# Three batches' output projection inside attention's last group, and the scan's Silu built from a tanh

## The chip, the cores and the metric

The kernel runs on one core of a Trainium2 chip. The metric is device time in microseconds: the median of three runs before the change is 1331.07 us (1330.6 to 1331.22). The engines are named as the profile names them: PE (TensorE matmul) and PEld (its weight loads), DVE (VectorE), ACT (ScalarE), POOL (GpSimd) and SP (SyncE, which here only issues DMAs).

## The reference

Four tokens-by-features layers on x of shape 4 x 1024 x 128, each added to x after a layernorm:

```python
x = x + mamba(layernorm(x))      # in-projection, causal conv of 4 taps, silu, selective scan, gate, out-projection
x = x + ffn(layernorm(x))        # shared expert + top 2 of 12 experts
x = x + attention(layernorm(x))  # 16 heads of 8, causal, out-projection out @ out_w.T + out_b
x = x + ffn(layernorm(x))        # the same weights again
```

What the change touches is the conv's `silu(conv(xBC) + b)` in the first layer, the attention's out-projection, and the layernorm of the last layer.

## The kernel before

All engines run their own instruction streams; a wait is a semaphore compared with a constant or with a count of the loop. Each layer is one or two blocks, and at the end of a block the engines meet.

**The scan** (`mamba_scan`, L237 to L756). The sequence is cut into 8 chunks of 128 tokens; a chunk has four steps, one for each batch (b = 0 to 3), and an item of the conv is one of the four feature chunks m of 128 rows, with all four batches beside each other (128 x 512). In step (n, b) the engines run, each in this order: PE the front of the next unit (transposes and C.B product, L410 to L411), the in-projection of the item seven ahead (L399), the back of the unit before (L431 to L435), the next unit's decays (L419, L420), and output transposes and projections of older units (L449, L454); ACT `tokens_first` (L511), `pre_copy` (L494, L496), the exponential of the decays (L517), the copy of the output transpose (L522), the squares (L531) and the projection's copy (L543); DVE three conv taps (L598) with `scores` (L608), `from_state`, `output` and `next_state` between them; POOL `gated` of the unit two before (L704, L708) and then `scaled` of the current unit (L720). PE's back of a unit waits for POOL's `scaled` of that unit. After ACT's step b = 1, `silu` takes the conv results of the next chunk from `acc` through four Silu activations of 128 x 512 into `xs` (L499 to L504); the next chunk's front waits for these. A table of ScalarE's functions is loaded ahead of the first Silu and again ahead of the next exponential.

**Ahead of the scan** the same functions run once for chunk 0, among the softplus, the cumulated sums (whose parts go out to memory and come back as `seg_t` and `seg_i`) and the clearing of tiles on POOL. Half of chunk 0's `seg_t` loads are issued by POOL, the others by SP.

**Attention** (`attn_groups`, L1786 to L2241) runs 16 groups of four heads, four groups for each batch, 18 steps a group. In a step PE computes two banks of scores (L2046), one set of score blocks for the row maxima of a later group (L2020, L2028), and one or two parts of the weighted sum (L2086); ACT takes each bank through an exponential (L2157), which runs at most three banks behind PE; DVE reduces the maxima (L2201) and twice a group normalises a half into `sh.comb` (L2212 to L2221); POOL masks. In the last group there are no maxima left.

**The route block of the last layer** (`ffn_route`, tag `f2`, L788 to L1240) projects the attention's result (PE transposes L930, ACT copies L1033, PE product L938, DVE addition L1104) in four rounds of two steps of four tiles, takes the moments (L1113, `merge_moments`), normalises on ACT (L1047), transposes on PE (L946), copies on ACT (L1052), and computes the router's logits on PE (L954); SP stores the normalised rows (L897). DVE then chooses the experts (`choose`, L1131 to L1148), first for 24 tiles, then for 8; PE counts (L1002, L1005), and DVE goes on at L1183 once the counts are there.

Of the kernel before, what the change touches and what calls it, by code (L numbers as in the profile page):

```python
# [17 lines left out]
P = 128  # L18
# [218 lines left out]
def mamba_scan(nc, sh, args):  # L237
    X, hT, zs = sh.X, sh.hT, sh.zs
    with ExitStack() as ctx:
# [39 lines left out]
        far_ready = sem("far_ready")  # L279
# [3 lines left out]
        hist_clear = sem("hist_clear")  # L283
        first_tap = sem("first_tap")
        xs_ready = sem("xs_ready")
        seg_signs = sem("seg_signs")
# [4 lines left out]
        seg_first = sem("seg_first")  # L291
# [80 lines left out]
        FIRST_IN = (LOADS_T // 2 + 1) * 16  # L372

        @block.sync
        def _(sp):
            sp.dma_start(seg_t[:].rearrange("r s b h t -> r (s b) (h t)"),
                         args["seg_signs"].unsqueeze(1).broadcast_to([SEG_ROWS, 2 * NB, SSM_HEADS * P])).then_inc(seg_signs, 16)
            sp.wait_ge(seg_step, 7)
            sp.dma_start(sh.cum_dram, parts[:].rearrange("p q x t -> p (q x t)")).then_inc(parts_out, 16)
            sp.wait_ge(seg_signs, 16)  # L380
            sp.wait_ge(far_ready, 3)
            sp.wait_ge(parts_out, 16)
            for n in range(CHUNKS):
                if n >= 2:
                    sp.wait_ge(decay_psum, (n - 1) * NB)
                for h in range(SSM_HEADS if n else SSM_HEADS // 2):
                    for q in range(2):
                        load_t(sp, n, h, q, seg_in)
                load_i(sp, n, seg_in)
                sp.wait_ge(seg_in, FIRST_IN + n * CHUNK_LOADS * 16)  # L390

        @block.tensor
        def _(pe):
# [8 lines left out]
            def front(unit):  # L402
                n, b, s = unit
                q, k = index(unit), b % 2
                if b == 0:
                    pe.wait_ge(xs_ready, (n + 1) * CONV_CHUNKS)
# [7 lines left out]
            def decays(unit):  # L414
                n, b, s = unit
                if b == 0:
                    pe.wait_ge(seg_in, n * (CHUNK_LOADS * 16) + FIRST_IN)
# [58 lines left out]
            pe.wait_ge(far_ready, 2)  # L476
            pe.wait_ge(cum_exp, 3)
            pe.wait_ge(seg_first, LOADS_T // 2 * 16)
# [7 lines left out]
        def _(act):  # L486
            def pre_copy(item):
# [3 lines left out]
                if odd:  # L491
                    act.wait_ge(hist_clear, 1)
                    nc.scalar.copy(pre[:, m, :, 0:HIST], pX[m % 2][:, :, P - HIST:])
# [51 lines left out]
            def step(unit):  # L545
                n, b, s = unit
                for stage, d in ((tokens_first, FRONT_AHEAD), (pre_copy, ITEMS_AHEAD), (decays, DECAY_AHEAD),
# [3 lines left out]
                if b == 1 and known(n, 0, CHUNKS - 1):  # L551
                    silu(n + 1, 1 - s)

            dtx = sh.dtx[:].rearrange("p t h -> p (t h)")
            pre_copy((0, 0, 0))
# [5 lines left out]
            pre_copy((0, 1, 0))  # L561
            act.wait_ge(sp_dve, 2)
# [5 lines left out]
            silu(0, 0)  # L568
            pre_copy((1, 0, 1))
            for k, dst in enumerate((sh.exp_cum[:], sh.coef[:, :, 1, :], sh.exp_last[:])):  # L570
# [11 lines left out]
        def _(dve):  # L582
            def tap(k):
                def stage(item):
# [10 lines left out]
                    if k == HIST:  # L595
                        dve.wait_ge(xs_ready, less(j, CONV_CHUNKS - 1))
# [41 lines left out]
            def step(unit):  # L638
                item = ITEMS_AHEAD - 1

# [12 lines left out]
            dve.wait_ge(hist_clear, 1)  # L653
# [25 lines left out]
            taps(3)  # L679
            for m in range(2):  # L680
                nc.vector.tensor_scalar(Wn[:, m, :], sh.W_outT[:, m, :], sh.norm_w[:, m:m + 1], None,
                                        ALU.mult).then_inc(wn_ready, 1)
            taps(4)
            dve.wait_ge(cum_exp, 3)
# [12 lines left out]
        def _(pool):  # L697
# [25 lines left out]
            def step(unit):  # L723
                for stage, d in ((gated, -GATED), (scaled, 0)):
# [3 lines left out]
            nc.gpsimd.memset(pre[:, :, :, 0:HIST], 0.0).then_inc(hist_clear, 1)  # L728
            nc.gpsimd.tensor_copy(sh.ident_bf[:], sh.ident[:]).then_inc(far_ready, 1)
            nc.gpsimd.tensor_scalar(far[:], sh.gt[:], -FAR, None, ALU.mult).then_inc(far_ready, 1)  # L730
            nc.gpsimd.memset(seg_i[:], 1.0).then_inc(far_ready, 1)
            nc.gpsimd.memset(H[:], 0.0).then_inc(h_ready, NB)
            pool.wait_ge(sp_dve, 10)
# [15 lines left out]
            pool.wait_ge(seg_signs, 16)  # L749
            pool.wait_ge(parts_out, 16)  # L750
            for h in range(SSM_HEADS // 2, SSM_HEADS):
                for q in range(2):
                    load_t(pool, 0, h, q, seg_first)
# [34 lines left out]
def ffn_route(nc, sh, args, tag):  # L788

    X = sh.X  # L790
    with ExitStack() as ctx:
        sb, ps, _ = alloc(nc, ctx, f"{tag}r")
        sem = sh.ffn_sem("route")
        stats = sb("stats", [P, TILES, 6])
# [82 lines left out]

        def both(stage, q):

            for n in range(ROUND * q, ROUND * (q + 1)):  # L880
                stage(n)

# [39 lines left out]
        def _(pe):  # L922
            def comb_transpose(n):

                if n >= 2:
                    pe.wait_ge(comb_ready, n - 1)
# [6 lines left out]
            def residual(n):  # L933
                pe.wait_ge(comb_ready, n + 1)
                if n >= 2:
                    pe.wait_ge(res_added, (n - 1) * RES_ADDS)
# [27 lines left out]
            for q in range(ROUNDS):  # L964
                both(h_transpose, q)
                both(logits, q)
                if AFTER_ATTENTION and q + 2 < ROUNDS:
                    both(residual, q + 2)
                if AFTER_ATTENTION and q + 3 < ROUNDS:
                    both(comb_transpose, q + 3)  # L970
# [57 lines left out]
        def _(act):  # L1028
            def comb_copy(n):
                act.wait_ge(comb_psum, n + 1)  # L1030
                if n >= 2:
                    act.wait_ge(res_psum, n - 1)
# [1407 lines left out]
```

## Time and profile before

| | us |
|---|---|
| median of the three runs | 1331.07 |
| the profiled execution | 1329.93 |
| its span, first to last instruction | 1328.1 |
| scan, L399 of the first chunk to the block's end | 37 to 215 |
| the first route block's front | 218.8 to 256 |
| attention's groups (last group from about 1001.0) | to 1025.2 |
| the last route block's front, to L1183 | 1025.2 to 1064.0 |
| the last layer's experts and sums | 1098 to 1328.1 |

Busy shares over the whole span: PE 84%, DVE 73%, ACT 65%, POOL 41%. An average hides stages with different limits, so a change is read from its own stage. The column PEclk of a view is the granted clock of TensorE as a share of 2.4 GHz: 1.00 is that level, 0.50 is 1.2 GHz.

### The profile page before, as it was taken

The page shows a single profiled execution, that of the slowest core. Times are in us where ns is not written, and L with a number is a line of the kernel's source. Part 1 is how long each engine was busy: PE and PEld are TensorE (multiplying, and loading weights), DVE is VectorE, ACT ScalarE, POOL GpSimd, SP SyncE. Part 2 cuts the span into 40 slices and gives each one's busy share as a digit, 9 for nine tenths or more (in the row PEclk, how much of TensorE's full clock was granted, in tenths as well). Part 3 has the DMA queues.
Part 4 walks back from the last instruction along what each step waited for, and adds up shares of the span by engine and source line. Part 5 has one row for each costly group of instructions (what it writes and reads, how often), then busy time and mean ns, then how long its engine had stood idle before and what let it go on. Part 6 is the DMA issues. An engine that isn't in the chain of part 4 may idle for free. (4 is left out here: it accounts for less than half of the span.)

```text
span 1328.1 us, 34211 instructions
## 1 busy us (share of the span) xinstructions
PE 1113.3 (84%) x9718; PEld 780.7 (59%) x9719; DVE 972.0 (73%) x2252; ACT 862.0 (65%) x2057; POOL 542.1 (41%) x628
## 2 busy tenths in 40 slices
PE   5699995869999974557998998989999878999991
PEld 4367674659999972322333333333333748999991
DVE  5688875876666656669997997979980795666666
ACT  4788885436666644432886887878887735666660
POOL 0356662056777761121221222221322046777771
PEclk9799996679999996665998999989999798999995
DMA  4000001601111114841112111211200341111117
GB/s 120 22 5 2 3 3 40 252 21 46 51 50 51 50 55 137 252 157 26 28 39 42 28 28 39 40 28 29 51 4 26 127 153 39 51 51 51 49 52 197
DMA packets 83431, 82.91 MB, mean 62 GB/s; under 512 B 17802, under 2 KB 68118, under 8 KB 83322
## 3 DMA queue, kind: packets, MB, share of 16 engines
q1 hardware_dynamic: 68730, 57.90, 15.5%
q0 software_dynamic: 10368, 21.53, 5.6%
q10 hardware_dynamic: 4224, 2.10, 0.5%
q8 instruction: 60, 0.98, 0.3%
q14 instruction: 49, 0.40, 0.1%
HBM read 51.99 MB, written 29.43 MB: 61 GB/s over the span
## 5 line engine op out<-in xcount | busy, mean ns | idle before, releaser
L2201 DVE TENSOR_REDUCE ag_cand<-ag_pM 128x8 f32<-128x1024 f32 (+2 forms) x288 | 339.1, 1220 | 33.9 <-PE ag_pM L2020 20.3
L2157 ACT ACTIVATE ag_Pt<-ag_pS 128x512 f32<-128x512 f32 x576 | 309.3, 601 | 83.6 <-PE ag_pS L2046 77.7
L2046 PE MATMUL ag_pS<-a_q,a_k 51*128 51x512 bf16 (+3 forms) x768 | 188.5, 337 | 11.8 <-issue 10.7
L2020 PE MATMUL ag_pM<-a_k,a_q 48*128 48x128 bf16 (+3 forms) x1152 | 174.1, 291 | 16.0 <-DVE ag_cand L2201 10.5
L2086 PE MATMUL ag_pO<-ag_Pt,a_vg 128*32 128x256 f32 (+2 forms) x2304 | 180.3, 396 | 0.4 <-POOL ag_Pt L1975 0.4
L784 POOL DMA_INDIRECT f_xg<-h_rows,f_source x152 | 149.3, 982 | 62.4 <-issue 36.6
L1975 POOL TENSOR_SCALAR_AFFINE_SELECT ag_Pt<-ag_Pt 128x512 f32<-128x512 f32 (+1 forms) x96 | 75.7, 789 | 230.2 <-ACT ag_Pt L2157 229.0
L2046 PEld LDWEIGHTS ag_pS<-a_q,a_k 51*128 51x128 bf16 x768 | 56.7, 95 | 140.3 <-ACT ag_Pt L2157 113.1
L1478 DVE SCALAR_TENSOR_TENSOR f2e_act_r<-f2e_pA,f2e_w,f2e_gl 128x128 f32<-128x128 f32 x228 | 66.0, 345 | 33.1 <-ACT f2e_gl L1432 31.6
L1478 DVE SCALAR_TENSOR_TENSOR f1e_act_r<-f1e_pA,f1e_w,f1e_gl 128x128 f32<-128x128 f32 x228 | 66.0, 345 | 31.1 <-ACT f1e_gl L1432 31.1
L1344 POOL DMA_INDIRECT results<-f2e_yb,f_row x76 | 75.6, 995 | 31.7 <-issue 21.7
L2020 PEld LDWEIGHTS ag_pM<-a_k,a_q 48*128 48x128 bf16 x1152 | 65.3, 98 | 39.2 <-DVE ag_cand L2201 29.3
L1344 POOL DMA_INDIRECT results<-f1e_yb,f_row x76 | 75.5, 994 | 31.3 <-issue 22.2
L2086 PEld LDWEIGHTS ag_pO<-ag_Pt,a_vg 128*32 128x32 f32 x2304 | 48.6, 109 | 66.1 <-issue 42.0
L1393 PE MATMUL f1e_pY<-f_We,f1e_act_r 128*128 x456 | 65.2, 279 | 4.3 <-DVE f1e_yb L1487 2.8
L1393 PE MATMUL f2e_pY<-f_We,f2e_act_r 128*128 x456 | 65.2, 279 | 4.0 <-issue 2.1
L1432 ACT ACTIVATE f2e_gl<-f2e_pG,f2e_w 128x128 f32<-128x128 f32 x228 | 66.7, 362 | 1.7 <-PE f2e_pG L1366 1.5
L1432 ACT ACTIVATE f1e_gl<-f1e_pG,f1e_w 128x128 f32<-128x128 f32 x228 | 66.7, 362 | 1.6 <-PE f1e_pG L1366 1.5
L1366 PE MATMUL f2e_pG<-f2e_xT,f2e_w 128*128 128x128 f32 x456 | 64.8, 279 | 0.0
L1458 DVE COPY f1e_w<-f_W 128x518 f32 x76 | 37.3, 490 | 37.1 <-PE f1e_pA L1366 19.1
L1366 PE MATMUL f2e_pA<-f2e_xT,f2e_w 128*128 128x128 f32 x456 | 64.4, 278 | 0.0
L1366 PE MATMUL f1e_pG<-f1e_xT,f1e_w 128*128 128x128 f32 x456 | 64.0, 277 | 0.0
(360 smaller groups left out, 2489.2 us busy)
## 6 DMA issues: line engine op xcount, KB each, us to landing
f_W<-in_We SPq DMA_DIRECT2D x8, 1152.0 KB, 11.1
qk_parts<-a_part SPq DMA_DIRECT2D x16, 384.0 KB, 3.1
a_q<-qk_parts SPq DMA_DIRECT2D x28, 192.0 KB, 3.8
a_k<-qk_parts SPq DMA_DIRECT2D x28, 192.0 KB, 4.3
f_We<-in_We SPq DMA_DIRECT2D x8, 576.0 KB, 12.3
all_big<-results SPq DMA_DIRECT2D x16, 256.0 KB, 3.3
qk_parts<-a_part SPq DMA_DIRECT2D x16, 256.0 KB, 3.6
f2e_back<-results SPq DMA_DIRECT2D x16, 256.0 KB, 5.5
```

Of the source, the lines that this page charges most:

```text
L784: nc.gpsimd.indirect_dma_start(sh.xg[j % UNROLL][:], None, sh.h_dram, bass.IndirectOffsetOnAxis(ap=sh.source[:, j:j + 1], axis=0)).then_in ...
L1344: nc.gpsimd.indirect_dma_start(sh.results, bass.IndirectOffsetOnAxis(ap=sh.row[:, j:j + 1], axis=0), yb[j % 2][:], None).then_inc(y_out[j ...
L1366: t = nc.tensor.matmul(p[:, k, :], w1[u][:, m * P:(m + 1) * P], xT[s][:], start=True, stop=True)
L1393: t = nc.tensor.matmul(pY[:, 0:D], act_r[s][:, k, :], sh.We2[:, ds(e, 1), k, :].rearrange("p a d -> p (a d)"), start=(k == 0), stop=(k == ...
L1432: t = nc.scalar.activation(gl[s][:, k, :], pG[s][:, k, :], ACT.Gelu, bias=w[:, BE1 + k:BE1 + k + 1])
L1478: t = nc.vector.scalar_tensor_tensor(act_r[s][:, k, :], pA[s][:, k, :], w[:, BE1 + KR + k:BE1 + KR + k + 1], gl[s][:, k, :], ALU.add, ALU. ...
L1975: nc.gpsimd.affine_select(diag, diag, pattern, ALU.is_ge, zero, base=0, channel_multiplier=-1).then_inc(masked, 1)
L2020: t = nc.tensor.matmul(pM[p][:, r, at * P:(at + count) * P], q[s][rows, j, qt * P:(qt + 1) * P], k[s][rows, j, first * P:(first + count) * ...
L2046: return nc.tensor.matmul(out[:, at * P:at * P + n], k[s][lanes, j, kt * P:(kt + 1) * P], q[s][lanes, j, tiles.start * P:tiles.stop * P], ...
L2086: t = nc.tensor.matmul(pO[32 * h:32 * h + 32, cols[0] * P:cols[1] * P], vg[s][:, key, h, :], src[:, at * P:at * P + n], start=first, stop= ...
L2157: nc.scalar.activation(Pt[u % UNIT_SLOTS][:, r, :], pS[slot][:], ACT.Exp, scale=SCALE).then_inc(s_taken, 1)
L2201: nc.vector.tensor_reduce(out, src, AX, ALU.max).then_inc(m_taken, 1)
```

## The change

Two edits that were one kernel each are made together.

1. *Silu from a tanh.* With the conv's weights and bias halved (two small products on POOL at the start), `acc` holds z/2, and silu(z) = acc * (1 + tanh(acc)). `tangent` puts a Tanh on ACT in place of the Silu. For m = 1 and 3 the rest is one DVE instruction, `(x + 1) * acc`; for m = 0 and 2 ACT adds 1 in a second activation and POOL multiplies by `acc`. The items m = 1, 0 of the next chunk stand at the head of step b = 1 on ACT, DVE and POOL, the items m = 3, 2 at the head of step b = 2. POOL's four `seg_t` loads of chunk 0 move to SP.
2. *Projection inside attention's last group.* Behind steps 1, 3, 5, 8, 11, 13 and 15 of the last group PE runs the transposes and the product of six of the eight projection steps (batches 0 to 2), DVE copies, adds and takes the moments. The last route block projects only the last two steps. Its normalisation moves from ACT to DVE (`normalise_rows`, L98), step by step with two buffers that wait for their store; DVE adds the two late steps ahead of n = 4, merges their moments ahead of n = 6, and takes the logits of step n - 2 behind step n.

```diff
@@ mamba_scan
+        def times_half(eng, engine, n, s, m):
+            x = xs[s][:, m, :, :]
+            eng.wait_ge(tanh_ready, tangents(n, m))
+            if m % 2:
+                engine.scalar_tensor_tensor(x, x, 1.0, acc[:, m, :, :], ALU.add, ALU.mult).then_inc(xs_odd, 1)
+            else:
+                engine.tensor_tensor(x, x, acc[:, m, :, :], ALU.mult).then_inc(xs_even, 1)
+        SILU_AT = {1: (1, 0), 2: (3, 2)}
...
-                for h in range(SSM_HEADS if n else SSM_HEADS // 2):
+                for h in range(SSM_HEADS):
...
-            def silu(n, s):
-                if known(n, 2, CHUNKS):
+            def tangent(n, s, m):
+                if m == 1 and known(n, 2, CHUNKS):
                     act.wait_ge(state_psum, (n - 1) * NB)
-                for m in range(CONV_CHUNKS):
-                    act.wait_ge(conv_tap, (n * CONV_CHUNKS + m + 1) * HIST)
-                    nc.scalar.activation(xs[s][:, m, :, :], acc[:, m, :, :], ACT.Silu).then_inc(xs_ready, 1)
+                act.wait_ge(conv_tap, (n * CONV_CHUNKS + m + 1) * HIST)
+                x = xs[s][:, m, :, :]
+                nc.scalar.activation(x, acc[:, m, :, :], ACT.Tanh).then_inc(tanh_ready, 1)
+                if m % 2 == 0:
+                    act.wait_ge(tanh_ready, tangents(n, m) - 1)
+                    nc.scalar.activation(x, x, ACT.Identity, bias=sh.ones[:, 0:1]).then_inc(tanh_ready, 1)
...
             def step(unit):                                   # ACT
                 n, b, s = unit
+                for m in SILU_AT.get(b, ()) if known(n, 0, CHUNKS - 1) else ():
+                    tangent(n + 1, 1 - s, m)
...
-                if b == 1 and known(n, 0, CHUNKS - 1):
-                    silu(n + 1, 1 - s)
...
             def step(unit):                                   # DVE, and the same on POOL for m % 2 == 0
+                for m in SILU_AT.get(b, ()) if known(n, 0, CHUNKS - 1) else ():
+                    if m % 2:
+                        times_half(dve, nc.vector, n + 1, 1 - s, m)
@@ ffn_route
             if AFTER_ATTENTION:
-                both(comb_transpose, 0)
-                both(residual, 0)
-                both(comb_transpose, 1)
-                both(residual, 1)
-                both(comb_transpose, 2)
+                both(comb_transpose, ROUNDS - 1)
+                both(residual, ROUNDS - 1)
+                h_transpose(0)
+                for n in range(STEPS):
+                    if n + 1 < STEPS:
+                        h_transpose(n + 1)
+                    logits(n)
...
+            def normalised_rows(n):                           # DVE
+                dve.wait_ge(rstd_done, 4 if n >= LATE else 2)
+                if n >= 2:
+                    dve.wait_ge(hT_psum, n - 1)
+                    dve.wait_ge(h_out[n % 2], n // 2 * 16)
+                normalise_rows(nc, dve, X, h, n % 2, n, mean, rstd, h_ready)
+            if AFTER_ATTENTION:
+                scales(0)
+                for n in range(STEPS):
+                    if n == LATE - 2:
+                        for late in range(LATE, STEPS):
+                            residuals(late)
+                            moments(late)
+                    if n == LATE:
+                        scales(1)
+                    normalised_rows(n)
+                    if n >= 2:
+                        biased_logits(n - 2)
+                choose(0, FIRST_CHOSEN)
+                both(biased_logits, ROUNDS - 1)
@@ attn_groups
+        EARLY_AT = (1, 3, 5, 8, 11, 13, 15)
...
+            def early(i):                                     # PE
+                if i >= 1:
+                    pe.wait_ge(early_done, PER_STEP * (i - 1) + 1)
+                    for j in range(GROUP):
+                        t = nc.tensor.matmul(pRes[:, j, :], cT[(i - 1) % 2][:, j, :], sh.Wo[:], start=True, stop=True)
+                    t.then_inc(early_psum, 1)
+                if i < EARLY_STEPS:
...
+                    for j in range(GROUP):
+                        heads = sh.comb[:, c * GROUP + j, b * (HEADS // HG):(b + 1) * (HEADS // HG), :].rearrange("p g c -> p (g c)")
+                        t = nc.tensor.transpose(pCT[:, j, :], heads, sh.ident[:])
+                    t.then_inc(early_psum, 1)
...
+            def early(i):                                     # DVE
+                if i >= 1:
+                    x = sh.X[:, (i - 1) * GROUP:i * GROUP, :]
...
+                    nc.vector.tensor_tensor(x, x, pRes, ALU.add).then_inc(early_done, 1)
...
+                        nc.vector.bn_stats(sh.stats[:, t, :], sh.X[:, t, :]).then_inc(early_done, 1)
+                if i < EARLY_STEPS:
+                    dve.wait_ge(early_psum, 2 * i + 1)
+                    nc.vector.tensor_copy(cT[i % 2][:], pCT).then_inc(early_done, 1)
```

## Rows read from the trace of the kernel before

**Rows 1.** Windows: us, then each engine's busy us (instructions), PEclk, DMA share, GB/s.

```profile
88.32:107.66 19.34, 18.57 (x109) 13.35 (x109) 16.39 (x41) 17.58 (x43) 11.51 (x12) 1.00 0.02 5
...
225.50:251.50 26.00, 21.39 (x96) 19.71 (x96) 20.22 (x87) 17.91 (x42) 0.00 (x0) 0.50 0.37 117
...
1001.00:1025.20 24.20, 21.54 (x234) 7.82 (x234) 1.64 (x6) 19.90 (x40) 5.59 (x8) 1.00 0.01 2
1025.20:1064.00 38.80, 31.84 (x227) 28.46 (x228) 26.31 (x106) 26.43 (x55) 0.43 (x1) 0.82 0.44 145
```

**Rows 2.** Timeline of PE in one chunk of the scan: start, duration, instructions.

```profile
102.03 0.49 PE L410 MATMUL m_pT<-all_ident,m_xs 128*128 128x128 f32 x3
...
103.44 1.00 PE L431 MATMUL m_pY<-m_xf,m_M 128*128 128x64 f32 x8
...
106.50 0.49 PE L410 MATMUL m_pT<-all_ident,m_xs 128*128 128x128 f32 x3
...
121.39 0.49 PE L410 MATMUL m_pT<-all_ident,m_xs 128*128 128x128 f32 x3
```

**Rows 3.** Timeline of ACT in the same chunk.

```profile
103.06 0.49 ACT L511 COPY m_xB<-m_pT 128x384 f32<-128x384 f32 x1
```

**Rows 4.** Groups by line, whole span: count, busy us, mean ns, idle before.

```profile
L504 ACT ACTIVATE m_xs<-m_acc 128x512 f32<-128x512 f32 x32 | 17.5, 618 | 0.1
...
L1754 ACT ACTIVATE a_part<-aq_pQ,all_bqk 128x512 bf16<-128x512 f32 x16 | 11.0, 687 | 25.2 <-PE aq_pQ L1768 25.2
...
L504 ACT ACT_TABLE_LOAD x8 | 10.3, 1283 | 0.1
...
L1986 POOL TENSOR_TENSOR all_X<-all_X,all_bo 128x512 f32<-128x512 f32 x8 | 9.8, 1256 | 0.0
...
L517 ACT ACT_TABLE_LOAD x7 | 9.0, 1283 | 0.1
```

**Rows 5.** Timeline of POOL, one step of the scan.

```profile
72.78 0.73 POOL L704 TENSOR_TENSOR m_y<-m_y,m_xf 128x256 f32<-128x256 f32 x1 [1.04 <-DVE m_y L636]
...
74.26 1.47 POOL L720 TENSOR_TENSOR m_xf<-m_xB,m_coef 128x768 f32<-128x768 f32 x1
```

**Rows 6.** Timeline of PE in attention's last group, one step.

```profile
1007.43 0.39 PE L2046 MATMUL ag_pS<-a_q,a_k 51*128 51x512 bf16 x2
...
1008.32 0.57 PE L2046 MATMUL ag_pS<-a_q,a_k 51*128 51x512 bf16 x2
```

**Rows 7.** Timeline of ACT in attention's last group, its last eight exponentials.

```profile
1017.28 4.03 ACT L2157 ACTIVATE ag_Pt<-ag_pS 128x512 f32<-128x512 f32 x8 [0.33 <-PE ag_pS L2046]
```

**Rows 8.** Timeline of PE in the last route block: two steps' product, two steps' transposes.

```profile
1030.00 2.05 PE L938 MATMUL f2r_pH<-all_Wo,f2r_cT 128*128 128x128 f32 x16 [0.24 <-ACT f2r_cT L1033]
1031.89 1.04 PE L930 MATMUL f2r_pH<-all_ident,all_big 128*128 128x128 f32 x8
```

**Rows 9.** Timeline of DVE in the last route block.

```profile
1028.03 0.69 DVE L1104 TENSOR_TENSOR all_X<-all_X,f2r_pH 128x512 f32<-128x512 f32 x1 [2.83 <-PE f2r_pH L938]
...
1031.15 0.17 DVE L109 TENSOR_TENSOR f2r_mean<-f2r_stats 128x8 f32<-128x8 f32 x1
...
1032.66 0.68 DVE L1104 TENSOR_TENSOR all_X<-all_X,f2r_pH 128x512 f32<-128x512 f32 x1
...
1051.98 0.45 DVE L1139 TENSOR_REDUCE f2r_top<-f2r_L 128x24 f32<-128x288 f32 x1
...
1057.76 0.20 DVE L1128 TENSOR_TENSOR f2r_L<-f2r_pY,all_br 128x48 f32<-128x48 f32 x1
...
1059.57 0.25 DVE L1139 TENSOR_REDUCE f2r_top<-f2r_L 128x8 f32<-128x96 f32 x1
...
1064.04 0.17 DVE L1183 TENSOR_SCALAR f2r_n_int<-f2r_pT 128x12 int32<-128x12 f32 x1 [0.91 <-PE f2r_pT L1005]
```

**Rows 10.** Timeline of DVE in the first block: four tiles normalised by `normalise_rows`.

```profile
25.88 1.11 DVE L98 TENSOR_SCALAR m_h<-all_X,m_mean,m_rstd 128x128 f32<-128x128 f32 x4 [1.08 <-PE m_pT L222]
```

**Rows 11.** DMA issues by line: KB each, median us from issue to landing.

```profile
h_rows<-f2r_h SPq DMA_DIRECT2D x8, 256.0 KB, 2.3
```

More of the change, by code:

```diff
@@ L723, in step @@
             def step(unit):
+                n, b, s = unit
+                for m in SILU_AT.get(b, ()) if known(n, 0, CHUNKS - 1) else ():
+                    if m % 2 == 0:
+                        times_half(pool, nc.gpsimd, n + 1, 1 - s, m)
                 for stage, d in ((gated, -GATED), (scaled, 0)):
@@ L748, in _ @@
             nc.gpsimd.tensor_tensor(parts[:, :, 2, :], rests, parts[:, :, 1, :], ALU.subtract).then_inc(seg_step, 1)
[L749 to L753, printed above, removed]
+            times_half(pool, nc.gpsimd, 0, 0, 2)
             pool.wait_ge(seg_step, 7)
@@ L1054, in _ @@
             if AFTER_ATTENTION:
-                both(comb_copy, 0)
-                both(comb_copy, 1)
+                both(comb_copy, ROUNDS - 1)
+                deviations(0)
+                for n in range(STEPS):
+                    if n == LATE:
+                        deviations(1)
+                    h_copy(n)
             if not AFTER_ATTENTION:
                 nc.scalar.copy(place_nos[:], spread(place_no_bf[:], PORTION)).then_inc(nos_ready, 1)
-            for q in range(ROUNDS):
+            for q in range(0 if AFTER_ATTENTION else ROUNDS):
                 deviations(q)
@@ L1062, in _ @@
                 both(h_copy, q)
-                if AFTER_ATTENTION and q + 2 < ROUNDS:
-                    both(comb_copy, q + 2)
             if AFTER_ATTENTION:
@@ L1799, in attn_groups @@
         rcp = sb("rcp", [P, HALF_TILES, HG, 1])
+        cT = [sb(f"cT{i}", [P, GROUP, P]) for i in range(2)]
         pM = [ps(f"pM{i}", [P, 2, HALF_SEQ]) for i in range(MAX_SLOTS)]
@@ L1821, in attn_groups @@
         rcp_ready = sem("rcp_ready")
+        early_psum = sem("early_psum")
+        early_done = sem("early_done")
         block = ctx.enter_context(nc.Block())
@@ L2118, in body @@
                             weighted(g - 1, (s - 1) % OPERANDS, part)
+                    if not follows(g, 1) and n in EARLY_AT:
+                        early(EARLY_AT.index(n))
             pe.wait_ge(sh.qk_first[0], 64)
@@ L2231, in body @@
                         join(g + 1, max_event(g, n + 1))
+                    if not follows(g, 1) and n in EARLY_AT:
+                        early(EARLY_AT.index(n))
+            def early(i):
+                if i >= 1:
+                    x = sh.X[:, (i - 1) * GROUP:i * GROUP, :]
+                    dve.wait_ge(biased, TILES // GROUP)
+                    dve.wait_ge(early_psum, 2 * i)
+                    nc.vector.tensor_tensor(x, x, pRes, ALU.add).then_inc(early_done, 1)
+                    dve.wait_ge(early_done, PER_STEP * (i - 1) + 2)
+                    for t in range((i - 1) * GROUP, i * GROUP):
+                        nc.vector.bn_stats(sh.stats[:, t, :], sh.X[:, t, :]).then_inc(early_done, 1)
+                if i < EARLY_STEPS:
+                    dve.wait_ge(early_psum, 2 * i + 1)
+                    nc.vector.tensor_copy(cT[i % 2][:], pCT).then_inc(early_done, 1)
             dve.wait_ge(cand_clear, 1)
```

115 lines of the change are left out of this document (67 added, 48 removed).

## The prediction

> **What bounds the kernel now.** I read the windows by stage first, because the busy shares of the whole span mix stages, and then the timelines of the three stages that the diff touches. In attention's last group PE is busy for 21.54 of 24.20 us and ACT for 19.90, while DVE has 1.64: PE sets the pace and DVE is free. In the last route block's front, 38.8 us to L1183, no engine is full (PE 31.84, DVE 26.31, ACT 26.43): a chain through DVE, ACT and PE sets its length, and its end, the two choices, is DVE's alone. In a chunk of the scan, 19.34 us, PE has 18.57, ACT 17.58, DVE 16.39 and POOL 11.51 [rows 1]. The timeline of PE tells these apart: a step that nothing holds up lasts 4.47 us (102.03 to 106.50), four of them make 17.88, and a chunk lasts 19.36 (102.03 to 121.39) [rows 2]. So in each of the seven chunk transitions 1.48 us are lost. ACT's step begins 1.03 behind PE's front [rows 2, 3], and in the transition ACT spends two table loads and four Silus on the next chunk, for which PE's front waits [rows 4].
>
> **The change part by part.** All sums are made on the profiled execution, 1329.93 us (span 1328.1 and 1.83 around it), 1.14 below the median of 1331.07.
>
> *Scan.* Per chunk ACT loses two loads, 2 x 1.28 = 2.57 us, and keeps four activations of 128x512 (0.55 apart, 0.62 alone) [rows 4]. The trace has no Tanh; I price it as the Silu, the same tile, within 0.55 to 0.69. Two "+1" come in; the nearest row is the Identity with a bias of the same size, 0.69 each (0.62, the Silu, if SBUF is read faster) [rows 4]. So ACT is lighter by 1.2 us per chunk. POOL gets two products: the nearest is its 128x512 sum, 1.26 [rows 4]; the upper end is its 128x768 product, 1.47 [rows 5]. DVE gets two instructions of 128x512, priced as the Identity, 0.69; between 16.39 + 1.4 and 19.36 there is room for them.
>
> What decides is the order on POOL. It works in order, and its product for m = 0 stands at the head of step 1, ahead of `gated` and `scaled`; PE's back (L431) of the same unit waits for `scaled`. With P1 the start of PE's front in step 1: ACT's step begins 1.03 later (103.06 against 102.03) [rows 2, 3], then come two Tanhs and a "+1", 0.55 + 0.62 + 0.69, and the result is there at about P1 + 2.95 with the hand-over. POOL then needs 1.26 for the product and 2.95 for `gated` and `scaled` (72.78 to the end of L720 at 75.73) [rows 5], so PE's back can start at about P1 + 7.28 with 0.12 for hand-overs. On PE's own pace it would start at 4.47 + 1.41 = P1 + 5.88, since a back starts 1.41 behind its front and POOL's `scaled` is used one step later [rows 2]. The back is 1.4 late. In step 2 the same lump meets the already shifted PE and costs about 0.3 more. A chunk is then 17.88 + 1.4 + 0.3 = 19.58, that is 0.2 longer than 19.36, and seven transitions give **+1.4**. Ends: if POOL's lump were hidden, PE alone would set 17.88, -1.48 x 7 = -10.4; if the products take 1.47 and the Tanhs 0.69, about 0.5 a chunk, +3.5. The likeliest is the value from the nearest rows.
>
> *Ahead of the scan.* One of four loads goes (1.28), a Tanh with its "+1" and products come. I take **0**: chunk 0's in-projection on PE and the weights' loads hide ACT there; without that cover it is 1.28 either way. The four `seg_t` loads past SP's queue and the halving of weights on POOL go to the same zero and the same bounds.
>
> *Attention's last group.* A step of PE is 0.89 long (1007.43 to 1008.32) [rows 6]; ACT's exponentials are 0.50 each (eight in 4.03) [rows 7] and stand at most three banks, 1.5 us, behind PE. PE now gets six steps of transposes and products. In the route block two steps' product takes 1.89 (1030.00 to 1031.89), 0.94 a step, and eight transposes 1.04, 0.50 a step as they follow each other [rows 8]: 6 x 1.44 = 8.7 us. PE's idle 2.66 [rows 1] is the most that can take them in, so at least 6.0 come on top. A lump of 1.44 uses that lead up once, and ACT has too little slack to win it back before the next lump. Walking the steps gives 6.8 to 7.8; I take **+7.3**, ends 6.0 and 8.7. DVE's part (copies, sums, moments) fits its 22 idle us; the price without that cover is a wait of PE at the next early step.
>
> *Last route block.* PE, ACT and DVE leave out six of eight projections, and DVE takes the normalisation. The new chain, in the times of before, from 1025.2: transposes and two copies of the late steps occupy ACT to about 1027.1 (the first sum follows a product of 0.94 at 1028.03 [rows 8, 9]); a table load of 1.28, then root, reciprocal and shift, 1.1, to 1029.5. A step's four tiles take DVE 1.11 [rows 10]. The two buffers wait for their store, 2.3 to landing [rows 11] and some 0.15 to issue: steps 0 and 1 end at 1030.6 and 1031.7, step 2 at 1034.2, step 3 at 1035.4. Here the clock enters. In the first route block, which has PE work of this kind alone, the granted clock is 0.50 although PE is busy for 21.39 of 26.0 us, 2.67 a step [rows 1]; before the change the projections lay between and the clock was 0.82 [rows 1]. I take 0.50, 1.2 GHz, for the new block. The logits of step 1 stand behind step 2's transposes and are done at 1034.2 + 2.7 = 1036.9. Two sums and eight moments, 3.1 (1028.03 to 1031.15) [rows 9], end at 1040.2; steps 4 and 5 at 1042.6; logits 3, again 2.7 behind step 4, at 1044.1. The scales of the late steps take 1.5 (1031.15 to 1032.66) [rows 9] and 0.8 more because the root stands on ACT behind the copy of step 5: 1046.4; steps 6 and 7 end at 1049.0, logits 5 at 1050.5. Choosing for 24 tiles takes 5.8 (1051.98 to 1057.76) and from the choice for 8 tiles to L1183 are 4.47 (1059.57 to 1064.04) [rows 9]: with 0.3 for the logits between, L1183 is at 1061.3 instead of 1064.0, **-2.7**. At full clock each of the three waits on logits is shorter by about 1.4, half of 2.67, and with 0.1 for hand-overs it is -7.0; with longer stores, -1.8.
>
> **Sum:** 0 + 1.4 + 7.3 - 2.7 = +6.0, so 1335.9 for the profiled execution and **1337.1** for the median.
>
> **The rivals.**
>
> *The scan becomes PE's own* (the other side, faster). If `scaled` of step 1 is ready by P1 + 5.88, the lump costs nothing and the scan gives -10.4: 1331.07 + 4.6 - 10.4 = 1325.3. For it: POOL has idle time, 1.04 before L704 in the row [rows 5], and it could absorb the lump if POOL's `scaled` of the unit before were done earlier or the product came sooner by 1.4. Against it: the product cannot start before ACT's "+1". Seven chunks gain 7 x (1.48 - L) for a back that is L late in all; with the other 4.6 the whole is at zero for L = 0.8 and measurably faster below L = 0.4, where I reckon 1.7.
>
> *The clock stays at 2.4 GHz in the route block.* For it: the block starts right behind a group at 1.00 [rows 1]. Against it: the first route block. Then -7.0 in place of -2.7: 1332.8.
>
> *DVE's product holds up POOL.* It is the first instruction of DVE in the scan's steps that reads both inputs from SBUF (the taps take one from PSUM), and it falls beside POOL's product and `scaled`. If it stretches them by its own 0.69 once a chunk, 7 x 0.69 = 4.8 more: 1341.9. Nothing in the trace shows such a stretch yet: L720 keeps 1.47 beside DVE's work [rows 5]. The Trainium skill (GPSIMD Engine Reference, "8. Key points") has POOL sharing its SBUF interfaces with VectorE, with contention where DVE's instruction has two SBUF inputs, which speaks for this rival.
>
> *The change doesn't do what it says.* If Tanh and the exponential don't share a table, ACT loads four times a chunk instead of never: 17.58 - 2.57 + 2 x 0.69 + 4 x 1.28 = 21.5 us of ACT work [rows 1, 4] against a chunk of 19.36, so 2.2 longer, seven times, in place of the 1.4: 1337.1 - 1.4 + 15.4 = 1351. No row shows a Tanh, so the trace neither excludes it nor bears it out; I give it little, since the exponentials, copies and squares of a step already run without a load between them (eight loads in all at L504 and seven at L517) [rows 4]. The Trainium skill (ScalarE: Activation LUTs, "Table sets: the hidden batching unit") lists tanh in the same set as exp.
>
> **How the numbers follow.** Forecast 0.49, the scan at PE's pace 0.18, full clock 0.20, POOL held up 0.10, four loads 0.03. About 0.2%, 2.7 us, is what a measurement of this kernel can tell from no change. Faster: the scan's rival, 0.18. Same: the clock's rival, 0.20. Slower: the rest, 0.62. The forecast's own range is 1334 to 1341 (attention 6.0 to 8.7, route -1.8 to -4, scan 0 to +3.5). The range over the cases goes from 1325.0 to 1342.5, from the scan's rival to POOL's.
>
> **What the profile would show.** In the scan: no table load in the steps; L720's rows with a wait before POOL's product that ends with ACT's "+1"; PE's back (L431) waiting for POOL in step 1; chunk length 19.6 (17.9 for the first rival). In the last group: PE busy for about 30 us, its end 7 us later. In the last route block: granted clock near 0.5, DVE waiting for PE's logits, L1183 36 us behind attention's end instead of 38.8. The prediction is wrong if the chunk falls below 19, if attention's last group grows by less than 5, or if the front to L1183 is below 33.

## The result and the profile after

The changed kernel takes 1339.19 us (median of 11 runs, 1335.99 to 1345.97) against 1331.07: a ratio of 1.0068 with a 95% interval of 1.0056 to 1.0081, that is 7.5 to 10.8 us slower. Forecast were 1337.1, slower. The profiled execution has a span of 1336.1 us, 8.0 more than before.

The 8.0 are read by stage, from the times at which the same instruction stands in both traces. In the changed kernel the front of a unit is L425, PE's back L446, POOL's `scaled` L747, the products L384 (POOL) and L382 (DVE), the Tanh L517 and its "+1" L520, the early product and transposes L2167 and L2175, the reciprocal L2298 and the counts' reader L1239 (L410, L431, L720, L2216 and L1183 before).

| stage | before | after | difference | forecast |
|---|---|---|---|---|
| start to the scan's first front (L410, L425) | 60.72 | 59.36 | -1.4 | 0 |
| to the scan's last projection | 156.09 | 160.47 | +4.4 | +1.4 |
| to the first counts | 40.56 | 39.42 | -1.1 | 0 |
| to the reciprocal in attention's last group (992.39, 994.25) | 735.02 | 735.00 | 0 | 0 |
| to its last reciprocal (1024.62, 1035.70) | 32.23 | 41.45 | +9.2 | +7.3 |
| to L1183, L1239 (1064.04, 1072.04) | 39.42 | 36.34 | -3.1 | -2.7 |
| to the end | 264.06 | 264.06 | 0 | 0 |

Windows of the changed kernel: one chunk of the scan, the last group up to its last exponential, its tail, the last route block's front (columns as in [rows 1]).

```profile
1003.00:1032.30 29.30, 27.99 (x278) 14.55 (x270) 14.09 (x40) 19.36 (x38) 4.53 (x7) 1.00 0.01 2
1032.30:1036.28 3.98, 2.20 (x32) 1.05 (x28) 0.55 (x2) 0.68 (x2) 0.96 (x2) 1.00 0.00 0
1036.28:1072.04 35.76, 27.52 (x155) 25.29 (x156) 23.63 (x92) 10.63 (x15) 0.43 (x1) 0.62 0.57 197
101.27:121.07 19.80, 18.63 (x110) 13.15 (x109) 18.17 (x43) 16.28 (x40) 13.96 (x14) 1.00 0.01 3
```

They answer to [rows 1]. A chunk is 19.80 us long instead of 19.34, though ACT has become lighter (17.58 to 16.28); DVE (16.39 to 18.17) and POOL (11.51 to 13.96) have more to do. The last group and the route block are read further below.

*The scan.* PE in one chunk of the changed kernel:

```profile
101.27 0.49 PE L425 MATMUL m_pT<-all_ident,m_xs 128*128 128x128 f32 x3
...
105.74 0.49 PE L425 MATMUL m_pT<-all_ident,m_xs 128*128 128x128 f32 x3
...
108.67 1.08 PE L446 MATMUL m_pY<-m_xf,m_M 128*128 128x64 f32 x8 [0.94 <-issue]
...
111.81 0.49 PE L425 MATMUL m_pT<-all_ident,m_xs 128*128 128x128 f32 x3
...
121.07 0.49 PE L425 MATMUL m_pT<-all_ident,m_xs 128*128 128x128 f32 x3
```

POOL in the step that begins at 101.27:

```profile
104.28 1.27 POOL L384 TENSOR_TENSOR m_xs<-m_xs,m_acc 128x512 f32<-128x512 f32 x1 [4.09 <-ACT m_xs L520]
105.52 0.72 POOL L731 TENSOR_TENSOR m_y<-m_y,m_xf 128x256 f32<-128x256 f32 x1
106.42 0.73 POOL L735 TENSOR_TENSOR m_y<-m_y,m_zs 128x256 f32<-128x256 f32 x1 [0.18 <-POOL m_y L731]
107.10 1.47 POOL L747 TENSOR_TENSOR m_xf<-m_xB,m_coef 128x768 f32<-128x768 f32 x1
```

POOL stands idle for 4.09 us until ACT's "+1" is there, and only then do its product, `gated` and `scaled` follow, to 108.57. PE's back starts at 108.67. With P1 = 101.27, the start of PE's front in step 1, that is P1 + 7.40, where P1 + 5.88 is its own pace. The step from 105.74 to 111.81 lasts 6.07 instead of 4.47. The profile calls the wait "issue"; the releaser has to be found on POOL's timeline. In the next step L446 is another 0.3 late, and two steps at 4.47 close the chunk.

DVE's two products in the same chunk:

```profile
102.96 0.69 DVE L382 SCALAR_TENSOR_TENSOR m_xs<-m_xs,m_acc 128x512 f32<-128x512 f32 x1 [0.95 <-ACT m_xs L517]
...
107.74 1.38 DVE L382 SCALAR_TENSOR_TENSOR m_xs<-m_xs,m_acc 128x512 f32<-128x512 f32 x1
```

The first waits 0.95 for ACT's Tanh at the head of DVE's step; the second takes twice its time, while POOL's L747 runs from 107.10 to 108.57 (more on this in the last section). In the last transition PE's steps are shorter, since no in-projection is left for them (from 180.55 on), and the same POOL lump shows there as PE's longest wait between the scan's first front and its last projection:

```profile
187.86 1.08 PE L446 MATMUL m_pY<-m_xf,m_M 128*128 128x64 f32 x8 [2.78 <-POOL m_xf L747]
```

Behind that wait the granted clock falls too: it is 0.84 over the step from 184.34 to 192.07, which lasts 7.73 us. Four traces hold the same scan, and in each of them PE waits 2.77 or 2.78 here, but the step's length goes with its clock: 6.65 us at 1.00 (split early steps, below), 7.73 at 0.84 (this one), 7.90 at 0.83 (the first edit alone) and 9.43 at 0.67 (the changed kernel with filled gaps, below).

### The profile page after: what moved, and what is told of

It reads as the page before. It is cut to its first block and busy times, and to the rows that moved or that the text cites. A ratio compares the mean times of both kernels' runs of the same rounds, so it can differ in the third digit from the quotient of the medians.

```text
span 1336.1 us, 34245 instructions
## 1 busy us (share of the span) xinstructions
PE 1115.0 (83%) x9718; PEld 784.4 (59%) x9719; DVE 997.2 (75%) x2290; ACT 839.1 (63%) x2018; POOL 559.7 (42%) x642
## 5 line engine op out<-in xcount | busy, mean ns | idle before, releaser
L1534 DVE SCALAR_TENSOR_TENSOR f1e_act_r<-f1e_pA,f1e_w,f1e_gl 128x128 f32<-128x128 f32 x228 | 66.0, 345 | 38.0 <-ACT f1e_gl L1488 36.4
L1422 PE MATMUL f1e_pA<-f1e_xT,f1e_w 128*128 128x128 f32 x456 | 64.6, 279 | 0.0
```

Source lines behind the costliest of these rows:

```text
L1422: t = nc.tensor.matmul(p[:, k, :], w1[u][:, m * P:(m + 1) * P], xT[s][:], start=True, stop=True)
L1534: t = nc.vector.scalar_tensor_tensor(act_r[s][:, k, :], pA[s][:, k, :], w[:, BE1 + KR + k:BE1 + KR + k + 1], gl[s][:, k, :], ALU.add, ALU. ...
```

## The experiments

Each is told beside the changed kernel or the kernel before. Times are medians; the ratio is to the kernel before.

### The two edits one by one

The first edit alone (the scan of the changed kernel, all else of the kernel before):

> The first edit alone: the scan with the tangent, everything else as before the change. By the comparison of the two traces the stage ahead of the scan gives -1.4 us and the scan +3.2, because POOL's product at the head of step 1 makes PE's back 1.5 us late in each chunk (19.81 a chunk instead of 19.36). Theory of separate edits: span +1.9, about 1333. Rival, that the edits act on each other: more than 2 us away from that.

1335.27 us, ratio 1.0018 (1.0002 to 1.0034), so 0.3 to 4.5 us slower. Its first counts are at 259.44 against 257.37, +2.1, as read from the two traces (+1.9). Its span is longer than that says, 1336.8, and the reason lies in code that it does not change: the stage from the first counts to the reciprocal takes 738.3 us instead of 735.0, and the last route block's front 42.8 instead of 38.8 us. Later runs show both again. The first of these stages takes 734.9 to 735.7 us in eight of the thirteen traces and 737.5 to 738.3 in the other five, with no edit that would explain it; so the span of one trace can be 3 us off.

The second edit alone, with the Silu as before:

> The second edit alone: early projection and the new last route block, the scan with its Silu as before (two of its semaphores joined into one). From the two traces the last group gives +9.2 and the route block -3.1: +6.1, about 1337. If the last group's price came from the changed scan, it would be near 1331.

1334.85 us, ratio 1.0024 (1.0011 to 1.0037), 1.5 to 4.9 us slower. Its stages give +9.2 in the last group (992.57 to 1034.03) and -2.8 in the route block (to 1070.65), with the scan as before: the price of the last group does not come from the changed scan. The timed difference is smaller than the +6.1 expected from the profiles. A likely reason is that the unchanged front is not always 38.8 us long (the clock, below), so that the kernel before is on the whole slower than its trace; this was not measured. The two edits' ratios add to 1.0042 against 1.0068 for both. The sum is known to about 0.002 either way, so the two intervals overlap, and whether the edits act on each other is not settled.

### Where POOL's product stands

The cut is abridged: one line in words stands for the loop that issues POOL's products.

```diff
-                products of this step (POOL)
                 for stage, d in ((gated, -GATED), (scaled, 0)):
                     if exists(at(unit, d)):
                         stage(at(unit, d))
+                products of this step (POOL)
```

> The changed kernel with POOL's product moved behind gated and scaled in the same step. If the lump at the head of POOL's step is what holds PE's back, the back starts 1.4 us behind its front again and a chunk takes 17.9 to 18.4: 1.4 to 1.9 less in each of seven transitions, 10 to 13 us less than the changed kernel, about 1327. Rival, that the added instructions on DVE (0.69 to 1.38 each) or their SBUF reads set the chunk: it stays at 19.5 to 19.8, and the time within 2 us of the changed kernel's.

> The first edit alone, with POOL's product behind scaled. If the lump is the cause: 1331 - 1.4 - (10 to 7) = 1319 to 1323, faster than before the change and than the changed kernel. If DVE's added instructions set the chunk: 1332 to 1334.

1338.59 us (ratio 1.0050, 1.0037 to 1.0063) and 1333.70 us (1.0022, 1.0009 to 1.0035): nothing like the 10 us expected, and within what the rival forecast. The stage from the first front to the last projection is 159.0 and 159.1 instead of 160.5. PE of the first of these kernels:

```profile
106.42 0.49 PE L425 MATMUL m_pT<-all_ident,m_xs 128*128 128x128 f32 x3
...
108.38 1.00 PE L446 MATMUL m_pY<-m_xf,m_M 128*128 128x64 f32 x8
...
112.42 0.55 PE L425 MATMUL m_pT<-all_ident,m_xs 128*128 128x128 f32 x3 [0.81 <-POOL m_xs L384]
```

Half of the theory held. The back no longer waits for POOL: 108.38 is P1 + 6.44 (P1 is 101.94 here), and of the 0.56 beyond P1 + 5.88 most is the in-projection, which starts late because it waits for DVE. But the front of the next chunk, at 112.42, now waits for POOL's product of m = 2. POOL in that step:

```profile
107.78 0.73 POOL L731 TENSOR_TENSOR m_y<-m_y,m_xf 128x256 f32<-128x256 f32 x1 [0.75 <-ACT m_sq L547]
108.69 1.01 POOL L735 TENSOR_TENSOR m_y<-m_y,m_zs 128x256 f32<-128x256 f32 x1 [0.18 <-POOL m_y L731]
109.66 1.47 POOL L747 TENSOR_TENSOR m_xf<-m_xB,m_coef 128x768 f32<-128x768 f32 x1
111.09 1.27 POOL L384 TENSOR_TENSOR m_xs<-m_xs,m_acc 128x512 f32<-128x512 f32 x1
```

POOL's chain of that step begins at 107.78 because DVE's output is late (it ends at 107.70), and DVE had stood for 0.95 at the head of the step before, for the first of that step's two Tanhs. The lump on POOL was the wait that ended last, not the only one: with two tangents in one step, and products that the very next step needs, ACT, DVE and POOL are late together. The rival (DVE sets the chunk) was not excluded by this.

### One tangent in each step

The items m = 0 to 2 of a chunk's buffer are read for the last time by the front of the chunk two before; only m = 3 is read later, by the back. So m = 0 can be taken a step earlier, and each of the four steps gets one tangent:

```diff
-        SILU_AT = {1: (1, 0), 2: (3, 2)}
+        def turn(unit):
+            n, b, s = unit
+            ahead, m = (2, 0) if b == NB - 1 else (1, b + 1)
+            items = [(n + ahead, (s + ahead) % 2, m)] if known(n, 0, CHUNKS - ahead) else []
+            if isinstance(n, int) and index(unit) == 0:
+                items = [(1, 1, 0)] + items
+            return items
...
```

On ACT a tangent stands behind `pre_copy` and ahead of `decays` (that of m = 3 at the head); on DVE the product of m = 3 stands behind tap 2 and that of m = 1 at the end of the step; on POOL the products stand at the end.

> The first edit alone, but with one tangent in each of the four steps (m = 0 a step earlier, in the step b = 3 of the chunk before), placed on ACT ahead of the decays, and the products behind the step's other work on POOL and DVE. Theory, that a chunk is long because both tangents of a step delay everything behind them on ACT, DVE and POOL and the products are then needed at once: PE's own pace returns, 17.9 to 18.5 a chunk instead of 19.8, last projection of the scan 5 to 9 us earlier than before the change, time 1322 to 1327. Rival, that DVE's added instructions (16.4 + 1.4 of 17.9 us a chunk) set the pace wherever they stand: 19 or more a chunk, time 1329 to 1334.

1325.11 us, ratio 0.9964 (0.9947 to 0.9981): 2.5 to 7.1 us faster than the kernel before, with the tangent alone. PE's fronts, and windows of two chunks of this kernel:

```profile
104.72 0.49 PE L431 MATMUL m_pT<-all_ident,m_xs 128*128 128x128 f32 x3
...
109.19 0.49 PE L431 MATMUL m_pT<-all_ident,m_xs 128*128 128x128 f32 x3
```

```profile
86.83:104.72 17.89, 17.89 (x110) 13.24 (x109) 17.52 (x44) 16.45 (x44) 14.90 (x15) 1.00 0.02 5
104.72:122.61 17.89, 17.89 (x110) 13.24 (x109) 17.31 (x43) 16.18 (x40) 14.48 (x14) 1.00 0.01 3
```

A chunk is 17.89, four steps of 4.47, and PE is busy for all of it. The same instructions stand on DVE (17.5 busy) and POOL as in the changed kernel; only their places differ. That excludes DVE's work as the bound and shows what [rows 2] had as PE's own pace. The edit does three things at once: one tangent in each step, another place for it on ACT, and the products behind the step's other work. Only the last was tried alone, on POOL, above; which of the other two is needed was not tried. Seven transitions at 1.45 would have been 10 us, and the last projection came only 5.4 earlier than before: the first chunk took 23.3 us (63.50 to 86.83) instead of 18.7. There two tangents stood in the first step, PE paused from 67.5 to 69.1, and from there to 79 its matmuls took about twice their time (granted clock 0.54, then 0.50). So the first tangent of chunk 1 went ahead of the first step:

```diff
             tokens_first((0, 0, 0))
+            tangent(1, 1, 0)
             steps(act, step)
```

> The spread tangents, with the first of chunk 1 moved ahead of the first step. In the spread kernel the first chunk took 23.3 us (63.5 to 86.83) against 18.7 before the change: DVE stood 3.07 us for two tangents in one step, PE paused, and its clock fell for some 8 us. Theory, that this start-up alone costs the missing gain: first chunk 18 to 20, the last projection of the scan 3 to 5 us earlier than in the spread kernel, time 1320 to 1323. Rival, that the clock falls there anyway: no change, 1325.

1323.81 us, ratio 0.9956 (0.9938 to 0.9973); the first chunk takes 18.95 (63.36 to 82.31) and the last projection stands at 207.92, 3.5 earlier than in the kernel above. The trace shows that the start-up was the cause; the times alone do not tell the two kernels apart (their intervals overlap), and the new one is 0.8 above the range expected.

### Attention's last group: full, or short of lead

Transposes and product of an early step, 1.5 us together, are put into steps of their own:

```diff
-        EARLY_AT = (1, 3, 5, 8, 11, 13, 15)
+        EARLY_AT = (1, 2, 4, 5, 6, 7, 9, 10, 11, 12, 13, 15)     # transposes, product, transposes, ...
```

> The changed kernel with each early step's transposes and product in steps of their own (twelve pieces of 0.5 or 1.0 us instead of seven of up to 1.5). Theory, that PE is full up to the last exponential and its idle time lies in the tail: the last group stays at +9.2 us (41.4 from the reciprocal before it to its last). Rival, that the size of a lump costs ACT's lead over PE: 37.5 to 39.

This kernel has a single profiled execution and no timed ratio. From reciprocal to reciprocal it shows 40.56 us (999.41 to 1039.97) against 41.45, where 32.23 is the group without early steps. So 0.9 of the 9.2 are the size of the lumps: the changed kernel's PE waits twice for 0.47 on ACT, and this one's does not. The other 8.3 stay. Two windows of the kernel before, the last group up to its last exponential and its tail, say why:

```profile
1001.00:1021.30 20.30, 19.41 (x206) 6.76 (x206) 1.10 (x4) 19.30 (x39) 4.71 (x7) 1.00 0.00 1
1021.30:1025.20 3.90, 2.13 (x28) 1.05 (x28) 0.55 (x2) 0.60 (x2) 0.89 (x2) 1.00 0.02 6
```

Of PE's 2.66 idle us, 1.77 lie in the tail, behind the place of the last early step, and 0.89 are spread over 20 us before it. In the changed kernel PE is busy for 27.99 of the 29.30 us before the tail, 8.6 more, and the tail is as long and as idle as it was (3.98, 1.78). Early work could not reach that gap. Of the 0.89 the changed kernel used nothing (PE is idle for 1.31 there), the split steps about 0.4.

### The clock in the last route block

Products without use, on a bank of PSUM that is free there, fill PE's gaps; first in the changed kernel, then in the kernel before:

```diff
+                FILL = {0: 8, 2: 5, 4: 12, 6: 8}
+                for j in range(FILL.get(n, 0)):      # ahead of h_transpose(n)
+                    nc.tensor.matmul(pH[0][:], sh.ident_bf[:], <128 x 512 of ident_bf>, start=True, stop=True)
```

> The changed kernel with 33 products of no use on PE in the gaps of the last route block. If the clock of 1.2 GHz is what keeps the chain of logits long, the block shows a granted clock near 1.0 and its front to the counts takes about 4 us less (31 to 33 instead of 35.8), time about 1335. Rival, that DVE and the stores set the chain: less than 1 us changes, time about 1339.

> The kernel before with 23 products of no use in the gaps of its last route block, where the granted clock was 0.72 to 0.82 in three executions of the same code and the front took 42.8 to 38.8 us. If the clock sets that spread: clock above 0.9, front at 35 to 37, time 2 to 5 us less than before. Rival, that ACT's and DVE's chain sets it: 38.8 and no change.

The changed kernel with filled gaps has 1338.66 us (ratio 1.0050, 1.0030 to 1.0071) and its front, by the window of its trace, has become 3.05 shorter:

```profile
1041.79:1074.50 32.71, 27.41 (x188) 20.88 (x189) 23.62 (x92) 10.74 (x15) 0.43 (x1) 0.84 0.59 202
```

What got shorter is DVE's wait for the logits. DVE in the changed kernel (norm behind the store of two steps earlier, and the logits of steps 1, 3 and 5):

```profile
1044.18 1.11 DVE L98 TENSOR_SCALAR f2r_h<-all_X,f2r_mean,f2r_rstd 128x128 f32<-128x128 f32 x4 [1.49 <-DMA h_rows<-f2r_h]
...
1048.08 0.21 DVE L1163 TENSOR_TENSOR f2r_L<-f2r_pY,all_br 128x48 f32<-128x48 f32 x1 [1.62 <-PE f2r_pY L988]
...
1055.08 0.21 DVE L1163 TENSOR_TENSOR f2r_L<-f2r_pY,all_br 128x48 f32<-128x48 f32 x1 [1.64 <-PE f2r_pY L988]
...
1061.17 0.21 DVE L1163 TENSOR_TENSOR f2r_L<-f2r_pY,all_br 128x48 f32<-128x48 f32 x1 [1.64 <-PE f2r_pY L988]
```

and with filled gaps:

```profile
1053.19 0.21 DVE L1167 TENSOR_TENSOR f2r_L<-f2r_pY,all_br 128x48 f32<-128x48 f32 x1 [0.47 <-PE f2r_pY L988]
...
1059.02 0.21 DVE L1167 TENSOR_TENSOR f2r_L<-f2r_pY,all_br 128x48 f32<-128x48 f32 x1 [0.47 <-PE f2r_pY L988]
...
1063.49 0.21 DVE L1167 TENSOR_TENSOR f2r_L<-f2r_pY,all_br 128x48 f32<-128x48 f32 x1 [0.47 <-PE f2r_pY L988]
```

Three waits from 1.63 to 0.47 are 3.5 us, about the 3.05 of the front. The clock sets these waits: eight logit products take 1.72 us in the changed kernel and 0.96 here, and the store's 1.49 does not change. The whole kernel hardly gained, though: 1338.66 is 0.5 below the changed kernel, the intervals overlap, and about 1335 was expected. In the trace the scan of this execution is 2.9 longer (163.4 against 160.5, with the 9.43 us step told above), which takes back what the front gave.

The kernel before with filled gaps has 1326.34 us, ratio 0.9969 (0.9952 to 0.9985): 2.0 to 6.4 us faster. Its one trace does not show that gain: the front is 1.4 shorter (37.40 against 38.80), the stage behind the counts 1.5 longer (265.5 against 264.0), and the span is 1328.0 as before. What speaks for the clock is how far the front goes in other traces of the same code. The front of the last route block, one window each: the kernel before with filled gaps; then, with that block's code unchanged, the first edit alone, the first edit with late products, and the spread tangents. [Rows 1] have the kernel before itself, 38.80 at 0.82.

```profile
1025.10:1062.50 37.40, 34.38 (x250) 28.56 (x251) 26.22 (x105) 26.54 (x55) 0.43 (x1) 0.91 0.42 139
```

```profile
1030.60:1073.40 42.80, 36.44 (x227) 32.86 (x228) 26.45 (x106) 26.47 (x55) 0.43 (x1) 0.72 0.43 147
```

```profile
1027.60:1067.90 40.30, 33.28 (x227) 29.60 (x228) 26.27 (x106) 26.43 (x55) 0.43 (x1) 0.79 0.46 156
```

```profile
1019.20:1059.40 40.20, 33.23 (x227) 29.53 (x228) 26.22 (x105) 26.44 (x55) 0.43 (x1) 0.79 0.46 155
```

DVE and ACT are busy for the same 26.3 and 26.5 us in all of them; only the granted clock and PE's busy time differ, and the length goes with them. For the same work this code takes between 38.8 and 42.8 us, at clocks from 0.82 down to 0.72, and the profiled 38.8 was a good one. The new block shows 0.58 to 0.62 and 35.8 to 36.4 us in four executions (the changed kernel, the second edit alone, the late product, the split early steps).

### The versions together

> The same with the products of no use in the gaps of the last route block, that block's work being as before the change. If the gains of the scan and of the clock add: 4 to 5 us below the kernel without them, 1316 to 1319. If the gain of the filled gaps was an accident of the runs: equal to the kernel without them.

> The same scan with the early projection in attention's last group and the filled gaps in its new route block. By the stages read so far the last group costs 9.2 us more and the front to the counts 33.3 instead of about 38 us: 4 to 5 us slower than the kernel that leaves the projection in the route block, 1321 to 1324. If the early projection pays once the clock is kept: equal or faster.

The spread tangents with filled gaps, the projection left in the route block: 1319.16 us, ratio 0.9921 (0.9899 to 0.9943), 7.6 to 13.4 us faster than before the change. The gains add: it is 4.7 us below the kernel without the filled gaps, at the upper end of what was expected. In the two traces 1.4 of this lie in the front (clock 0.91 against 0.82), so the rest is seen in the times alone. With the early projection as well: 1324.58 us, ratio 0.9961 (0.9946 to 0.9976), 5.4 us slower than that. There the clock was kept only in part, and the front was 35.4 us long, not the 32.7 of the first try:

```profile
1028.56:1063.94 35.38, 29.88 (x188) 22.45 (x189) 23.72 (x93) 10.54 (x15) 0.43 (x1) 0.76 0.63 218
```

That is a little more than the 4 to 5 us expected. So the early projection does not pay with the old scan or with the new one, and the best version timed is the one without it.

## Why the prediction was right, and where its steps missed

The direction, the time (1337.1 against 1339.19) and the range held. That the time came so close is in part luck: the scan and the last group together cost 4.9 us more than forecast, and 2.9 of that were taken back by the route block (-0.4) and by two stages for which 0 was put down (-1.4 and -1.1). By steps:

- **Ahead of the scan, 0; measured -1.4.** From the first in-projection of the conv to the first front it is 23.6 us in three kernels with the Silu and 23.3 to 23.4 in ten with the tangent: the change gives -0.2 to -0.3. The rest is an in-projection that began 1.07 earlier (36.05 against 37.12). It comes from PE's first eight products, from 17.05 us on, which the change does not touch: they take 2.89 us here, 3.69 in the kernel before, and 3.69 again in a kernel with this same code (the split early steps, where the in-projection begins at 37.16). The step stands; the larger part of the difference is no part of the change.
- **Scan, +1.4; measured +4.4.** It is beyond the upper end of +3.5. The mechanism was right in its place and nearly in its size: back at P1 + 7.40 where 7.28 was reckoned, 0.3 more in the next step, no table load left in the steps. The failing term is "seven transitions": six measure 0.5 on average, not 0.2, and the seventh 2.5 (the steps around them give 1.1 back). In that one PE has no in-projections left, its steps are 3.6 us, and it waits 2.8 for the same POOL chain. A lump that is late by its own length costs more where the pace is quicker. The clock that fell behind this wait is part of the 2.5: where it stayed at 1.00 (the split early steps) the seventh costs 1.9.
- **To the first counts, 0; measured -1.1.** The code is unchanged there, and the eleven kernels of the experiments show 39.6 to 40.7 us for it. In all thirteen traces the stage is shorter where its granted clock is higher: 39.42 at 0.52 in the changed kernel, 40.56 at 0.51 in the kernel before. The forecast has no term for this; no step of it is at fault.
- **The lump alone as the point of decision** (the first rival's "L") failed. With the lump moved, the next chunk's front waited for the same item's product. The rival's condition was not a matter of 1.4 us on POOL; with the tangents spread over four steps its chunk of 17.9 came out as 17.89.
- **DVE's product holds up POOL; the other way round.** In the changed kernel L747 keeps 1.46 to 1.49 in all 32 cases, and six of seven second products of DVE take 1.24 to 1.45 instead of 0.69 (the first of them 0.68). The expected contention was there and the loser was DVE, which started second; DVE had 1.6 us a chunk to spare by then and PE waited for POOL, so no share of the +4.4 could be put down to it alone.
- **Four table loads a chunk** did not come: Tanh, exponential, copies and squares run in the steps without a load. The Trainium skill (ScalarE: Activation LUTs, "Table sets: the hidden batching unit") has tanh and exp in one set and the copy in every set, and the trace agrees. Tanh takes 0.64 and "+1" 0.72 where 0.62 and 0.69 were taken; POOL's product 1.29 where 1.26.
- **Attention's last group, +7.3 with ends 6.0 and 8.7; measured +9.2.** It is beyond the upper end. PE's added work was right: 38.84 busy against 30.06 from reciprocal to reciprocal, 8.8 where 8.7 was reckoned. The failing step is "PE's idle 2.66 is the most that can take them in": 1.77 of it lie behind the last early step and could take in nothing, and the changed kernel used nothing of the other 0.89 either. And 0.9 of the price came from the size of the lumps, which the walk of the steps had put too low.
- **Last route block, -2.7; measured -3.1.** Clock 0.62 where 0.5 was taken (1.2 GHz from the first logits on), logits 1, 3 and 5 waited for PE, the front 35.8 us where 36 was said. The price of a wait on the slow logits, 1.4 by half of 2.67, measures 1.16. The chain's terms as written add to 1061.1 rather than 1061.3, which is -2.9. What the step did not see is that the block before, against which it is counted, has no fixed length: had its trace shown one of the 40.2 to 42.8 us of the later ones, the same 35.8 would read as -4.4 to -7.0. That it read -3.1 is luck as well.

## What to carry to other kernels

Count the idle time that added work is to use by where it lies: a window up to the last place of insertion, not a mean over the stage. When an in-order engine waits for a late operand, moving that instruction only helps if no one needs its result in the next step; one piece of the work in each step, behind that step's other work, took PE from 19.8 to its own 17.9 us a chunk, with the same instructions. A block whose granted clock differs between executions of the same code is worth a look before its arithmetic is: in the kernel before, a few products without use were worth as much as the reordered scan (ratios 0.9969 and 0.9964), while in the changed kernel they gained nothing that the times can show.

## What was not expected of the hardware

An instruction of DVE with both inputs in SBUF and one of POOL hold each other up in these traces, and the one that starts second pays. In the changed kernel it is DVE (0.69 to 1.38, above). In the kernel with spread tangents it is POOL in places such as this:

```profile
111.91 0.69 DVE L381 SCALAR_TENSOR_TENSOR m_xs<-m_xs,m_acc 128x512 f32<-128x512 f32 x1
```

```profile
111.99 1.93 POOL L756 TENSOR_TENSOR m_xf<-m_xB,m_coef 128x768 f32<-128x768 f32 x1
```

1.93 instead of 1.47, and DVE, which started 0.08 earlier, keeps 0.69. The Trainium skill (SBUF — State Buffer, "Who interferes with whom") has the two engines share a pair of ports under an exclusive lock, has a DVE instruction with two SBUF inputs contend with a POOL instruction that reads SBUF, and lets the order of issue decide who blocks; these rows agree on who is held up. The delay here, 0.46, is a little less than the 0.61 for which the two overlap. DVE's taps, with one input from PSUM, keep 0.74 or 0.75 beside POOL's work.

Also, PE stood at 1.2 GHz in the changed route block from the first logits on (granted clock 0.50 from 1044 to 1066). It was busy for 27.52 of the block's 35.76 us, and none of its waits from 1041.7 to 1062 was longer than 1.95. Four transposes take 1.09 there, and 0.63 in the kernel with filled gaps.
